# Where the MLP products stand in each step, which comes first in some steps, and a second home for the spectrum's activation

## The chip, the cores and the metric

The kernel runs on one core of one Trainium2 chip. The metric is the device time of one execution in microseconds (us); everything is fp32. A core has five engines that run side by side and meet at semaphores: TensorE (PE, matrix products; PEld is its loading of weights), VectorE (DVE), ScalarE (ACT), GpSimd (POOL) and SyncE (SP, which here issues DMAs). Each engine executes its own instructions strictly in program order, so a wait holds up everything behind it on that engine.

## The reference, cut to what matters

The input is 4 images of 64 channels and 128 x 128 pixels. Four layers follow one another: a box convolution, an AFNO stage of four blocks, and two more box convolutions. The change touches the AFNO stage alone. One of its blocks is:

```
xn = layernorm(x over channels)
xf = rfft2(xn, norm="ortho")
o1 = relu(xf times complex w1 + b1)         # 64 x 64 complex, for each frequency
o2 = o1 times complex w2 + b2               # zero where |real| and |imag| are both <= 0.01
x  = x + irfft2(o2)
h  = gelu(layernorm(x) @ mw1 + mb1)         # 64 -> 256
x  = x + (h @ mw2 + mb2)                    # 256 -> 64
```

## The kernel before, in words

The AFNO stage is the function `afno_layers`. One block on one image is a **run**; there are 16 (4 images by 4 blocks), two images alternating, so that the Fourier part of run n+1 is computed while run n's MLP goes on. A run's time is a **period** of 16 **steps** (q = 0 to 15; n counts periods from -2 to 16, and the first two have no MLP yet). Each engine's program is one loop over `periods()`; the order inside a step is written out by hand for each engine, and it is this order that the change rewrites.

**The MLP.** A step handles one block of 8 rows (1024 pixels of 64 channels), numbered Q = 16n + q, in five products on PE: `turn(Q+1)`, four transposes (L1734) of the normalised rows that POOL made (`normalise`, L1270); `mlp_up(Q, 0)` and `mlp_up(Q, 1)` (L1714), each two products with 64 contraction rows that run side by side in the two halves of the array, into the PSUM tile `wide`; `mlp_down(Q-1)` (L1725), products with 64 output columns, also side by side, into `result`; and `turn_back(Q-2)` (L1740), four transposes into the same `result`. Between them ACT runs `operand` (L1545, copies the transposes), `gelu(Q, j)` (L1539, empties `wide`) and `mlp_delta` (L1552, adds the bias), and DVE runs `residual` (L1428). `wide` has one buffer, so each up product waits for the gelu before it:

```
pe.wait_ge(s_hid, HC * i + j)        # L1711, in mlp_up(i, j): every earlier gelu is done
```

**The Fourier parts.** A step has four slots (s = 0 to 3), 64 in a period; `parts(n, q, s, ...)` calls on every engine what the slot holds:

- slots 3, 7, 17, 18: inverses 4 to 7 of run n (PE L1642 and L1646, 8 rows and their mirror rows each). ACT copies the odd half into the one buffer `odd` (L1495), DVE adds (L1366, L1367, L1371), POOL subtracts (L1258); ACT's copy of inverse j waits for POOL's work on inverse j-1;
- slots 19 to 22 (step 4's last, step 5's first three): the forward transform of run n+1, 16 groups of channels, four to a slot (PE L1660; DVE and ACT copy alternate groups into `g`, L1126 to L1129, L1382 and L1502);
- slots 23 to 41 (steps 5 to 10): the spectrum, 17 chunks of frequencies in a pipeline. Chunk t passes `dft_h` (PE L1689, 8 instructions of 128 columns), a copy to `xf` (ACT L1526), the first mixing product (PE L1680, 512 columns), relu into `o1` (ACT L1519), the second mixing product (PE L1671, 8 instructions), then bias, magnitude and comparison on DVE (L1397, L1414, L1417) and the masking on POOL (L1312). In slot t PE runs L1671 for chunk t-2, L1680 for t-1, L1689 for t. The first of them waits until the whole of `g` is there, last of all a memset of DVE (L1390) behind ACT's last copy;
- slots 44 to 47 (step 11): the backward transform, 16 groups (PE L1704); slots 48, 49, 51, 53: inverses 0 to 3 of run n+1.

**The statistics.** For the layer norms each step sums one strip of 16 rows: ACT squares it (`square`, L1573), DVE sums strip and squares (`sum_up`, L1445 and L1447), and the reciprocal root is 12 small DVE instructions (`root`, L985 to L1005). POOL makes the next run's input from it (`next_y`, L1282; `fold`, L1293 and L1295).

A step's order on PE is, before: `mlp_up(Q, 0)`, slot 0, `turn_back`, `turn`, slot 1, `mlp_up(Q, 1)`, slot 2, `mlp_down(Q-1)`, slot 3 (in step 11 slot 0 comes behind `turn`). ACT's, DVE's and POOL's follow it. A slot without parts is empty.

## Time and profile before

| | us |
|---|---|
| median of 3 runs | 3581.37 |
| lowest and highest | 3580.07, 3583.23 |
| the profiled execution | 3576.51 |
| its span in the trace | 3574.7 |
| PE busy | 3260.3 (91%) |
| DVE busy | 2413.1 (68%) |
| ACT busy | 2210.3 (62%) |
| POOL busy | 1648.1 (46%) |

The span is the time from the first to the last recorded instruction. Busy times are unions over an engine's instructions; PE's are pipelined and their ends modelled, so that on PE the distance from one start to the next says more than a duration. A wait is shown as the idle time before an instruction, with the instruction that released it.

### The profile page before, as it was taken

The page shows a single profiled execution, that of the slowest core. Times are in us where ns is not written, and L with a number is a line of the kernel's source. Part 1 is how long each engine was busy: PE and PEld are TensorE (multiplying, and loading weights), DVE is VectorE, ACT ScalarE, POOL GpSimd, SP SyncE. Part 2 cuts the span into 40 slices and gives each one's busy share as a digit, 9 for nine tenths or more (in the row PEclk, how much of TensorE's full clock was granted, in tenths as well). Part 3 has the DMA queues.
Part 4 walks back from the last instruction along what each step waited for, and adds up shares of the span by engine and source line. Part 5 has one row for each costly group of instructions (what it writes and reads, how often), then busy time and mean ns, then how long its engine had stood idle before and what let it go on. Part 6 is the DMA issues. An engine that isn't in the chain of part 4 may idle for free. (4 is left out here: it accounts for less than half of the span.)

```text
span 3574.7 us, 52777 instructions
## 1 busy us (share of the span) xinstructions
PE 3260.3 (91%) x18285; PEld 1965.9 (55%) x18285; DVE 2413.1 (68%) x4148; ACT 2210.3 (62%) x3477; POOL 1648.1 (46%) x1389
## 2 busy tenths in 40 slices
PE   6946699999999999998999999999999999979689
PEld 2735364647464646464646464646464646334257
DVE  4956676767676676666666767676767665636677
ACT  3954466666666666667666666666656565646468
POOL 4445545464645454545454545555454543210242
PEclk7968899999999999999999999999999999989889
DMA  9850001010101010313120101111111111356898
GB/s 326 273 183 24 30 31 65 31 65 31 65 30 65 30 65 30 118 48 142 48 89 31 65 30 65 36 65 41 55 42 54 42 54 42 138 193 188 265 301 239
DMA packets 250280, 334.08 MB, mean 93 GB/s; under 512 B 22305, under 2 KB 195617, under 8 KB 242609
## 3 DMA queue, kind: packets, MB, share of 16 engines
q1 hardware_dynamic: 241664, 315.29, 26.0%
q0 software_dynamic: 7904, 15.57, 1.6%
q8 instruction: 144, 2.36, 0.3%
q14 instruction: 104, 0.84, 0.1%
q10 hardware_dynamic: 464, 0.02, 0.0%
HBM read 188.06 MB, written 142.74 MB: 93 GB/s over the span
## 5 line engine op out<-in xcount | busy, mean ns | idle before, releaser
L1539 ACT ACTIVATE images<-a_wide,a_up_b 128x1024 f32<-128x1024 f32 x512 | 569.4, 1112 | 187.9 <-PE a_wide L1714 186.5
L1714 PE MATMUL a_wide<-images 64*128 64x512 f32 x2048 | 579.7, 641 | 37.1 <-ACT images L1539 36.4
L1312 POOL TENSOR_TENSOR images<-a_o,a_mag 128x256 f32<-128x256 f32 (+1 forms) x512 | 360.8, 731 | 401.7 <-DVE a_mag L1417 401.7
L1725 PE MATMUL a_result<-images 128*64 128x512 f32 x2048 | 495.9, 604 | 31.9 <-DVE images L1428 31.7
L1270 POOL TENSOR_TENSOR images<-images,a_stat 128x512 f32<-128x512 f32 x256 | 268.2, 1049 | 520.4 <-DVEq L1462 503.3
L1397 DVE TENSOR_TENSOR a_o<-a_bank,a_mix_b 128x512 f32<-128x512 f32 (+1 forms) x272 | 181.1, 666 | 266.8 <-PE a_bank L1671 260.8
L1689 PEld LDWEIGHTS a_bank<-a_dft_h,a_g 128*128 128x128 f32 x2080 | 272.4, 191 | 129.0 <-issue 129.0
L1671 PEld LDWEIGHTS a_bank<-a_mix,a_o 128*128 128x128 f32 x2080 | 252.8, 191 | 149.7 <-issue 130.9
L1519 ACT ACTIVATE a_o<-a_bank,a_mix_b 128x512 f32<-128x512 f32 (+2 forms) x272 | 181.7, 668 | 202.9 <-PE a_bank L1680 202.9
L1671 PE MATMUL a_bank<-a_mix,a_o 128*128 128x128 f32 x2080 | 298.0, 285 | 5.4 <-DVE a_o L1397 3.2
L1725 PEld LDWEIGHTS a_result<-images 128*64 128x64 f32 x2048 | 128.0, 136 | 313.5 <-issue 290.5
L1447 DVE TENSOR_REDUCE a_stat<-a_sq 128x16 f32<-128x1024 f32 x240 | 290.3, 1210 | 9.4 <-ACT a_sq L1573 8.3
L1258 POOL TENSOR_TENSOR images<-images,a_odd 128x512 f32<-128x512 f32 (+1 forms) x128 | 161.6, 1262 | 288.4 <-DVE images L1367 279.4
L1660 PE MATMUL a_bank<-dft_w,images 128*128 128x128 f32 x2048 | 246.6, 279 | 48.1 <-POOL images L1295 46.1
L1552 ACT ACTIVATE images<-a_result,a_down_b 128x512 f32<-128x512 f32 x256 | 175.8, 687 | 185.4 <-PE a_result L1725 185.1
L1714 PEld LDWEIGHTS a_wide<-images 64*128 64x128 f32 x2048 | 157.3, 185 | 238.9 <-issue 202.6
L1445 DVE TENSOR_REDUCE a_stat<-images 128x16 f32<-128x1024 f32 x232 | 281.3, 1212 | 4.8
L1660 PEld LDWEIGHTS a_bank<-dft_w,images 128*128 128x128 f32 x2048 | 236.0, 193 | 83.7 <-POOL images L1295 46.1
L1428 DVE TENSOR_TENSOR images<-a_result,images 128x512 f32<-128x512 f32 x256 | 175.3, 685 | 156.0 <-PE a_result L1740 155.9
L1689 PE MATMUL a_bank<-a_dft_h,a_g 128*128 128x128 f32 x2080 | 277.3, 275 | 1.8 <-DVE a_g L1390 1.8
L1680 PE MATMUL a_bank<-a_xf,a_mix_fold 128*128 128x512 f32 (+1 forms) x544 | 270.0, 578 | 0.8 <-ACT a_xf L1526 0.8
L1573 ACT ACTIVATE a_sq<-images 128x1024 f32<-128x1024 f32 x216 | 227.5, 1053 | 66.5 <-DVE a_stat L1447 42.8
(203 smaller groups left out, 6064.3 us busy)
## 6 DMA issues: line engine op xcount, KB each, us to landing
rows<-images SPq DMA_DIRECT2D x112, 512.0 KB, 2.8
images<-rows SPq DMA_DIRECT2D x105, 512.0 KB, 4.2
box_xc<-in_x SPq DMA_DIRECT2D x16, 1024.0 KB, 16.3
box_x<-in_x SPq DMA_DIRECT2D x64, 256.0 KB, 4.4
turned<-box_o SPq DMA_DIRECT2D x64, 256.0 KB, 3.5
images<-turned SPq DMA_DIRECT2D x16, 1024.0 KB, 12.3
planes<-box_work SPq DMA_DIRECT2D x64, 256.0 KB, 3.3
box_xc<-planes SPq DMA_DIRECT2D x16, 1024.0 KB, 19.3
```

The source lines that it names most:

```text
L1270: G.tensor_tensor(rows(y2[:, i % 2]), x[:, row:row + HB], r[:, :, None].broadcast_to([P, HB, C]), ALU.mult).then_inc(s_y2, 1)
L1312: ins = G.tensor_tensor(y[n % 2][:, :, to].rearrange("p c k -> p k c"), o2[:, j % 3, lo:4, r], mask[:, lo:4], ALU.mult)
L1445: V.tensor_reduce(stat[:, 0, r % SETS, kind - 1, u * SH:(u + 1) * SH], strip, AX.X, ALU.add)
L1447: V.tensor_reduce(stat[:, 1, r % SETS, kind - 1, u * SH:(u + 1) * SH], squares_of(r, kind, u), AX.X, ALU.add).then_inc(s_sq_read, 1)
L1539: A(hidden[:, i % 2, j], wide[:], ACT.Gelu, bias=up_b2[:, l, j:j + 1]).then_inc(s_hid, 1)
L1573: A(squares_of(r, kind, u), strip, ACT.Square).then_inc(s_sq, 1)
L1660: mm = M(bank[i % 4][:, c * P:(c + 1) * P], y[n % 2][:, 4 * i + c, :], dft_w[:], start=True, stop=True)
L1671: mm = M(bank[3][:, k * P:(k + 1) * P], o1[:, k * P:(k + 1) * P], mix2[:, l], start=True, stop=True)
L1680: M(bank[2][:, 0:cols], mix1_fold[:, l], xf[:, 0:cols], start=True, stop=True).then_inc(s_mix1, 1)
L1689: mm = M(bank[0][:, k * P:(k + 1) * P], g[:, first_kw(t) + k].rearrange("p r c -> p (r c)"), dft_h[:], start=True, stop=True)
L1714: mm = M(wide[:, half * BANK:(half + 1) * BANK], up_fold[cs, l, j * P:(j + 1) * P], yc[cs, i % 2], start=True, stop=True)
L1725: mm = M(result[half * C:(half + 1) * C, :], down[:, l, j, :], hidden[:, i % 2, j, half * BANK:(half + 1) * BANK], start=j == 0, stop=j == ...
```

## The change

It is in `afno_layers` alone, and takes out and adds no arithmetic; the 16 MLP blocks, 17 chunks and 8 inverses of a run stay.

- PE's MLP products of a step stand together, as `mlp_up(Q, 1)`, `mlp_down(Q-1)`, `mlp_up(Q+1, 0)`, behind the slot that `window_after(q)` names: slot 3, but slot 2 in steps 4 and 12, slot 1 in step 5 (where `mlp_up(Q+1, 0)` alone comes behind slot 3). ACT's `gelu(Q, 1)` and `mlp_delta(Q-1)` move to the same place; `gelu(Q, 0)` stays first in the step.
- Slot 0 comes ahead of the transposes in steps 5, 6, 10 and 12 (`SLOT_FIRST`), else behind them.
- In a spectrum slot PE runs chunk t-2's second mixing product last, not first. Its input, the relu's output, has two homes: `o1` for even chunks and the buffer `odd` for odd ones, with waits that keep it apart from the inverses' use of `odd`.
- DVE's two sums of a strip stand in two slots, one each; step 1's root moves from slot 1 to slot 2.

```diff
 FORWARD_SLOT, SPECTRUM_SLOT, BACKWARD_SLOT = 19, 23, 44
+SLOT_FIRST = (5, 6, 10, 12)
 NEXT_SLOTS = (48, 49, 51, 53)
+def window_after(q):
+    return {4: 2, 5: 1, 12: 2}.get(q, 3)
...
+        def o1_of(j):
+            return odd[:].rearrange("p h c -> p (h c)") if j % 2 else o1[:]
...
@@ DVE: the step
-                    parts(n, q, 0, inverse, forward, spectrum, backward)
+                    if q in SLOT_FIRST:
+                        parts(n, q, 0, inverse, forward, spectrum, backward)
                     if 0 <= Q - 2 < BLOCKS * RUNS:
                         residual(Q - 2)
+                    if q not in SLOT_FIRST:
+                        parts(n, q, 0, inverse, forward, spectrum, backward)
...
+                    late = 3 if q == 5 else 2 if q % 4 == 3 and fresh(n) else 1
                     for s in range(1, 4):
                         parts(n, q, s, inverse, forward, spectrum, backward)
-                        if s == (3 if q == 5 or q % 4 == 3 and fresh(n) else 1):
-                            for strip in (strips_at(n, 12)[1:] if q == 13 else []) + strips_at(n, q)[:1]:
-                                sum_up(*strip)
+                        strips = (strips_at(n, 12)[1:] if q == 13 else []) + strips_at(n, q)[:1]
+                        if s == late:
+                            for strip in strips[:-1]:
+                                sum_up(*strip, 0)
+                                sum_up(*strip, 1)
+                        if s - late in (0, 1):
+                            for strip in strips[-1:]:
+                                sum_up(*strip, s - late)
...
-                            if q == 1 and s == 1:
+                            if q == 1 and s == 2:
                                 root(r, range(ROOT_STEPS))
@@ ACT: inverse, spectrum
+                    if j == 0:
+                        act.wait_ge(s_mix2, N_CHUNK * (n + 1) - 1)
...
-                        if j >= 1:
-                            act.wait_ge(s_mix2, before + j)
+                        if before + j >= 2:
+                            act.wait_ge(s_mix2, before + j - 1)
+                        if j == 1 and n:
+                            act.wait_ge(s_x_up, INVERSES * n)
...
-                        A(o1[:, first:cols], bank[2][:, first:cols], ACT.Relu, bias=mix1_b[:, l:l + 1]
+                        A(o1_of(j)[:, first:cols], bank[2][:, first:cols], ACT.Relu, bias=mix1_b[:, l:l + 1]
@@ ACT: the step
-                    mlp = 0 <= Q < BLOCKS * RUNS
-                    if mlp:
+                    if 0 <= Q < BLOCKS * RUNS:
                         gelu(Q, 0)
-                    parts(n, q, 0, inverse, forward, spectrum, backward)
+                    if q in SLOT_FIRST:
+                        parts(n, q, 0, inverse, forward, spectrum, backward)
                     if 0 <= Q + 1 < BLOCKS * RUNS:
                         operand(Q + 1)
-                    if q != 12 and not (q % 4 == 3 and fresh(n)):
-                        for strip in strips_at(n, q):
-                            square(*strip)
-                    parts(n, q, 1, inverse, forward, spectrum, backward)
-                    if mlp:
-                        gelu(Q, 1)
-                    if q == 12:
-                        for strip in strips_at(n, q)[:1]:
-                            square(*strip)
...
-                    parts(n, q, 2, inverse, forward, spectrum, backward)
-                    if 0 <= Q - 1 < BLOCKS * RUNS:
-                        mlp_delta(Q - 1)
-                    parts(n, q, 3, inverse, forward, spectrum, backward)
...
+                    for s in range(4):
+                        if s or q not in SLOT_FIRST:
+                            parts(n, q, s, inverse, forward, spectrum, backward)
+                        if s == 0 and q != 12 and not (q % 4 == 3 and fresh(n)):
+                            for strip in strips_at(n, q):
+                                square(*strip)
+                        if s == 1 and q == 12:
+                            for strip in strips_at(n, q)[:1]:
+                                square(*strip)
...
+                        if s == window_after(q):
+                            if 0 <= Q < BLOCKS * RUNS:
+                                gelu(Q, 1)
+                            if 0 <= Q - 1 < BLOCKS * RUNS:
+                                mlp_delta(Q - 1)
...
@@ PE: spectrum(n, t): the block of chunk t - 2 (L1665 to L1673) moves behind the one of chunk t
+                    j = t - 2
+                    if 0 <= j < N_CHUNK:
+                        pe.wait_ge(s_o1, before + j + 1)
+                        if j >= 1:
+                            pe.wait_ge(s_o2, before + j)
+                        for k in range(chunk(j)):
+                            mm = M(bank[3][:, k * P:(k + 1) * P], o1_of(j)[:, k * P:(k + 1) * P], mix2[:, l],
+                                   start=True, stop=True)
+                        mm.then_inc(s_mix2, 1)
@@ PE: the step
-                    mlp = 0 <= Q < BLOCKS * RUNS
-                    if mlp:
-                        mlp_up(Q, 0)
-                    if q != BACKWARD_SLOT // 4:
+                    if q in SLOT_FIRST:
                         parts(n, q, 0, inverse, forward, spectrum, backward)
                     if 0 <= Q - 2 < BLOCKS * RUNS:
                         turn_back(Q - 2)
                     if 0 <= Q + 1 < BLOCKS * RUNS:
                         turn(Q + 1)
-                    if q == BACKWARD_SLOT // 4:
-                        parts(n, q, 0, inverse, forward, spectrum, backward)
-                    parts(n, q, 1, inverse, forward, spectrum, backward)
-                    if mlp:
-                        mlp_up(Q, 1)
-                    parts(n, q, 2, inverse, forward, spectrum, backward)
-                    if 0 <= Q - 1 < BLOCKS * RUNS:
-                        mlp_down(Q - 1)
-                    parts(n, q, 3, inverse, forward, spectrum, backward)
+                    for s in range(4):
+                        if s or q not in SLOT_FIRST:
+                            parts(n, q, s, inverse, forward, spectrum, backward)
+                        if s == window_after(q):
+                            if 0 <= Q < BLOCKS * RUNS:
+                                mlp_up(Q, 1)
+                            if 0 <= Q - 1 < BLOCKS * RUNS:
+                                mlp_down(Q - 1)
+                        if s == max(window_after(q), 3 if q == 5 else 0) and 0 <= Q + 1 < BLOCKS * RUNS:
+                            mlp_up(Q + 1, 0)
```

## Rows read from the trace of the kernel before

Steps 0 to 6 below are of period 4, steps 12 and 14 of period 3.

**Rows 1.** The page: span, and the granted TensorE clock by slice.

```profile
span 3574.7 us, 52777 instructions
...
PEclk7968899999999999999999999999999999989889
```

**Rows 2.** Busy times of each engine in two stretches.

```profile
core 0: us, PE busy (x) PEld busy (x) DVE busy (x) ACT busy (x) POOL busy (x), PEclk, DMA share, GB/s
...
1166.00:1249.00 83.00, 83.00 (x508) 55.83 (x507) 58.98 (x112) 51.84 (x83) 38.12 (x44) 1.00 0.09 33
1298.40:1474.70 176.30, 171.00 (x975) 103.13 (x973) 123.36 (x215) 110.37 (x163) 91.05 (x77) 1.00 0.14 49
```

**Rows 3.** Timeline (start, us), PE around one up product in step 6.

```profile
1178.99 1.06 PE L1689 MATMUL a_bank<-a_dft_h,a_g 128*128 128x128 f32 x8
1179.88 0.60 PE L1740 MATMUL a_result<-ident,images 128*128 128x128 f32 x4
...
1181.84 1.05 PE L1689 MATMUL a_bank<-a_dft_h,a_g 128*128 128x128 f32 x8
1182.83 1.13 PE L1714 MATMUL a_wide<-images 64*128 64x512 f32 x4
1183.88 1.16 PE L1671 MATMUL a_bank<-a_mix,a_o 128*128 128x128 f32 x8
1184.88 1.02 PE L1680 MATMUL a_bank<-a_xf,a_mix_fold 128*128 128x512 f32 x2
```

**Rows 4.** Timeline, steps 0 to 2: PE's waits, and DVE beside POOL.

```profile
1123.42 1.13 PE L1714 MATMUL a_wide<-images 64*128 64x512 f32 x4 [0.28 <-ACT images L1539]
...
1133.45 1.06 POOL L1270 TENSOR_TENSOR images<-images,a_stat 128x512 f32<-128x512 f32 x1
1133.49 1.10 DVE L985 SCALAR_TENSOR_TENSOR a_stat<-a_stat 128x64 f32<-128x64 f32 x1
...
1140.26 1.94 PE L1725 MATMUL a_result<-images 128*64 128x512 f32 x8 [1.15 <-DVE images L1428]
```

**Rows 5.** Timeline, step 12 and, in the last row, step 14.

```profile
1097.97 1.94 PE L1725 MATMUL a_result<-images 128*64 128x512 f32 x8
1098.08 1.11 ACT L1539 ACTIVATE images<-a_wide,a_up_b 128x1024 f32<-128x1024 f32 x1
1098.34 0.69 DVE L1371 TENSOR_TENSOR images<-a_bank,images 128x512 f32<-128x512 f32 x1
...
1099.10 1.05 ACT L1573 ACTIVATE a_sq<-images 128x1024 f32<-128x1024 f32 x1
...
1099.83 1.12 PE L1642 MATMUL a_bank<-a_g,a_idft_e 128*128 128x512 f32 x2
...
1112.92 1.94 PE L1725 MATMUL a_result<-images 128*64 128x512 f32 x8 [0.88 <-DVE images L1428]
```

**Rows 6.** Timeline, step 4: the last two inverses and what follows.

```profile
1155.58 1.94 PE L1725 MATMUL a_result<-images 128*64 128x512 f32 x8
1155.78 1.31 POOL L1258 TENSOR_TENSOR images<-images,a_odd 128x512 f32<-128x512 f32 x1
...
1157.19 0.60 ACT L1495 ACTIVATE a_odd<-a_bank 128x512 f32<-128x512 f32 x1 [2.29 <-POOL images L1258]
```

**Rows 7.** Timeline, end of step 5: last forward group to the spectrum's first slot.

```profile
1175.31 1.94 PE L1725 MATMUL a_result<-images 128*64 128x512 f32 x8
...
1176.90 0.17 DVE L1390 MEMSET a_g<- 1x128 f32 x1 [0.82 <-ACT a_g L1502]
...
1177.22 0.46 PE L1689 MATMUL a_bank<-a_dft_h,a_g 128*128 128x128 f32 x2
```

**Rows 8.** Timeline, step 6: ACT in the spectrum's third slot.

```profile
1181.45 1.05 ACT L1573 ACTIVATE a_sq<-images 128x1024 f32<-128x1024 f32 x1
...
1183.11 0.61 ACT L1526 ACTIVATE a_xf<-a_bank 128x512 f32<-128x512 f32 x1
```

**Rows 9.** One line's instructions (min/median/max ns): the mask's comparison on DVE.

```profile
L1417 DVE TENSOR_SCALAR a_mag<-a_mag x272: 194/294/1940, 320.5 to 3019.5; 128x256 f32<-128x256 f32 x128, 128x64 f32<-128x64 f32 x8
```

More of the change, by code:

```diff
@@ L1428, in residual, with sum_up @@
                     V.tensor_tensor(x[:, row:row + HB], rows(result), x[:, row:row + HB], ALU.add).then_inc(s_res, 1)
-                def sum_up(r, kind, u):
+                def sum_up(r, kind, u, part):
                     if kind == 1:
                         n, k = divmod(r + 1, SETS)
-                        dve.wait_ge((s_x, s_x_up)[u], INVERSES * n + 2 * k + 2)
                         row = strip_row(k, u)
@@ L1438, in sum_up @@
                         n -= 2
-                        if fresh(n):
+                        strip = strip_of(n, k, u)
+                    to = stat[:, part, r % SETS, kind - 1, u * SH:(u + 1) * SH]
+                    if part == 0:
+                        if kind == 1:
+                            dve.wait_ge((s_x, s_x_up)[u], INVERSES * n + 2 * k + 2)
+                        elif fresh(n):
                             dve.wait_ge(s_stage, 2 * (SETS * fresh_count(n) + k) + u + 1)
@@ L1442, in sum_up @@
                             dve.wait_ge(s_res, BLOCKS * n + 4 * k + 2 * u + 2)
-                        strip = strip_of(n, k, u)
-                    i = squares_before(r, kind, u)
-                    V.tensor_reduce(stat[:, 0, r % SETS, kind - 1, u * SH:(u + 1) * SH], strip, AX.X, ALU.add)
-                    dve.wait_ge(s_sq, i + 1)
-                    V.tensor_reduce(stat[:, 1, r % SETS, kind - 1, u * SH:(u + 1) * SH], squares_of(r, kind, u), AX.X, ALU.add
-                                    ).then_inc(s_sq_read, 1)
+                        V.tensor_reduce(to, strip, AX.X, ALU.add)
+                    else:
+                        dve.wait_ge(s_sq, squares_before(r, kind, u) + 1)
+                        V.tensor_reduce(to, squares_of(r, kind, u), AX.X, ALU.add).then_inc(s_sq_read, 1)
                 def root(r, js):
@@ L1512, in spectrum @@
                         act.wait_ge(s_mix1, before + j + 1)
-                        if j >= 1:
-                            act.wait_ge(s_mix2, before + j)
+                        if before + j >= 2:
+                            act.wait_ge(s_mix2, before + j - 1)
+                        if j == 1 and n:
+                            act.wait_ge(s_x_up, INVERSES * n)
                         first = 0
                         if j == 1:
-                            A(o1[:, 0:1], bank[2][:, 0:1], ACT.Relu, bias=mix1_b0[:, l:l + 1])
+                            A(o1_of(j)[:, 0:1], bank[2][:, 0:1], ACT.Relu, bias=mix1_b0[:, l:l + 1])
                             first = 1
-                        A(o1[:, first:cols], bank[2][:, first:cols], ACT.Relu, bias=mix1_b[:, l:l + 1]
+                        A(o1_of(j)[:, first:cols], bank[2][:, first:cols], ACT.Relu, bias=mix1_b[:, l:l + 1]
                           ).then_inc(s_o1, 1)
@@ L1598, in _ @@
-                    parts(n, q, 1, inverse, forward, spectrum, backward)
-                    if mlp:
-                        gelu(Q, 1)
-                    if q == 12:
-                        for strip in strips_at(n, q)[:1]:
-                            square(*strip)
-                    if q % 4 == 3 and fresh(n):
-                        if n + 2 < RUNS:
-                            fill_stage(n, q // 4, 0)
-                        for strip in strips_at(n, q):
-                            square(*strip)
@@ L1609, in _ @@
-                    parts(n, q, 2, inverse, forward, spectrum, backward)
-                    if 0 <= Q - 1 < BLOCKS * RUNS:
-                        mlp_delta(Q - 1)
-                    parts(n, q, 3, inverse, forward, spectrum, backward)
-                    if q == 12:
-                        for strip in strips_at(n, q)[1:]:
-                            square(*strip)
+                    for s in range(4):
[7 more added lines that the diff above has]
+                                square(*strip)
+                        if s == 1 and q % 4 == 3 and fresh(n):
+                            if n + 2 < RUNS:
+                                fill_stage(n, q // 4, 0)
+                            for strip in strips_at(n, q):
+                                square(*strip)
+                        if s == window_after(q):
[3 more added lines that the diff above has]
+                                mlp_delta(Q - 1)
+                        if s == 3 and q == 12:
+                            for strip in strips_at(n, q)[1:]:
+                                square(*strip)
@@ L1664, in spectrum @@
                     before, l = N_CHUNK * n, layer_of(n)
-                    j = t - 2
-                    if 0 <= j < N_CHUNK:
-                        pe.wait_ge(s_o1, before + j + 1)
-                        if j >= 1:
-                            pe.wait_ge(s_o2, before + j)
-                        for k in range(chunk(j)):
-                            mm = M(bank[3][:, k * P:(k + 1) * P], o1[:, k * P:(k + 1) * P], mix2[:, l],
-                                   start=True, stop=True)
-                        mm.then_inc(s_mix2, 1)
                     j = t - 1
```

2 lines of the change are left out of this document (added).

## The prediction, made before the changed kernel had run

> **What bounds the kernel now.** I read the page first. Its span is 3574.7 us [rows 1]; sixteen runs of 176.3 us [rows 2] are 79% of it, all in the loop that is changed. Then the busy times by stretch. In steps 5 to 10 PE is busy 83.00 of 83.00 us; over a whole run of 16 steps it is idle for 5.3 of 176.3 us, at a granted clock of 1.00 throughout, which is the upper of its two levels [rows 2]. So PE's program is the bound, and steps 5 to 10 have no wait to lose. Two things can change a run: what PE's instructions cost in their new order, and which waits come up where an instruction has lost the work that stood between it and its producer. I read both from the timelines.
>
> **What is saved, 1: changes of shape.** Look at starts, not durations [rows 3]. Eight 128-column instructions take 0.89 us ahead of a transpose (1178.99 to 1179.88), 0.99 ahead of an up product (1181.84 to 1182.83) and 1.00 behind one (1183.88 to 1184.88). A visit to the half-array products thus costs 0.10 + 0.11 = 0.21 us of switching. Before, a run has 33 visits: 16 `mlp_up(Q, 1)`, 10 `mlp_up(Q, 0)` that follow a filled slot 3, 7 `mlp_down` that follow a filled slot 2. After, it has 17 (one in each step, two in step 5). 16 x 0.21 = **-3.3 us a run**.
> The Trainium skill, "TensorE: Matmul & The Clock Gate", Part 3, The mechanism, has a rule that speaks against this: weight loads overlap running products only where their row groups differ. By it a full-array product would expose its load behind another full one too, and a merged visit would save nothing. The rows disagree: the eight full ones follow each other at 0.11 us though each loads its own weights. I go by the rows and keep the rule as a rival.
>
> **What is saved, 2: waits.** In rest steps `mlp_up(Q, 1)` waits 0.28 us (0.35 with the modelled tail) for `gelu(Q, 0)`, as only the transposes stand between [rows 4]. In steps 0 and 1 the inverse of slot 3 now stands there, four 512-column instructions, more than covers 0.35: -0.35 each. Step 2's down product waits 1.15 us for a residual that DVE reaches behind the root and inverse 5. That DVE chain starts earlier now, and the root's first instruction, 1.10 us where the others take 0.23, as it ran beside a POOL instruction that ended at 1134.51 [rows 4], is half relieved; but PE comes earlier as well: -0.3 net. Together **-1.0 us a run**. Steps 2, 3, 13, 14 and 15 keep their order on PE.
>
> **What is lost: waits that lose their cover.** PE executes in order, and `mlp_up(Q+1, 0)` now stands directly behind `mlp_down(Q-1)`, so `gelu(Q, 1)` must be done when that ends.
> - Step 12. ACT's square of the new strip now stands ahead of `gelu(12, 1)`. It needs inverse 1's L1371, which ends at 1098.34 + 0.69 = 1099.03. Square to 1100.15 (1.05), gelu to 1101.26 (1.11), a semaphore: 1101.3. The down product ends at 1099.83 [rows 5]. **+1.5.** Inverse 2 is queued behind it on PE, and inverse 3's odd half then sits on ACT behind square, gelu, operand and square. DVE's four sums and the residual that step 14's down product already waits 0.88 for [rows 5] follow that: **+0.5** (an estimate from these durations; between 0 and 1).
> - Step 4. `gelu(4, 1)` now stands behind ACT's copy of inverse 7, which waits 2.29 us for POOL and ends at 1157.19 + 0.60 = 1157.79. Gelu to 1158.90, semaphore: 1159.0. The down product starts at 1155.58 and takes 1.86 (as in rows 5), less 0.1 to 0.2 for the visits saved: done at 1157.3 [rows 5, 6]. **+1.7**, and the whole forward transform is queued behind.
> - Step 5. From the end of the last forward group, 1175.31, to the first spectrum product, 1177.22, pass 1.91 us of copies and a memset, at present exactly filled by the down product [rows 7]. It moves two slots earlier; nothing else stands there. **+1.9.** The relu's second home and chunk t-2's later place do not help: this wait is for `g`.
> - Step 6. In the spectrum's third slot ACT has operand, square, two relus and the copy to `xf`, done at 1183.11 + 0.61 = 1183.72 [rows 8]. PE is through with that slot at 1182.7 [rows 3]; before, an up product stood behind it, now the next mixing product that needs `xf`. **+1.1.**
> Sum of the four places: **+6.7 us a run**.
>
> **At nothing, or bounded.** Chunk t-2's product last in its slot: PE has no wait there now [rows 2], so more time for the relu brings nothing; its cover is the slot's other two products. The second home adds waits on ACT that are long past; without that cover an odd chunk's relu would be late by an inverse. In steps 7 to 9 four slots follow each other without the MLP between. There DVE's comparison, 0.29 us as a rule but up to 1.94 beside POOL [rows 9], can delay the bias addition that the next chunk's product waits for, which has about 1 us to spare. From below 0 (four slots in which it falls well), from above 1.94 - 0.29 - 1.0 = 0.65 in each of four steps, 2.6 a run; I take **+0.2**, near the lower end, since the median is the short one. DVE's split sums shorten what stands ahead of an addition; priced in the same 0.2. DMAs are not moved: the reloads' waits start from POOL's work, whose order is unchanged.
>
> **Sum.** -3.3 - 1.0 + 6.7 + 0.2 = +2.6 us a run, 15 runs with MLP and a following spectrum: +39. Run 15 gains its two short waits and the last step 14 has no stall to deepen; where runs 6 to 8 stage fresh images their longer gelu waits in steps 0 and 1 are covered too: -3 together. **+36 us.** Against the profiled execution's own 3576.5 us that is 3612.5; the median of the runs is 4.9 above that execution, so 3617.5, rounded 3618.
>
> **Rivals.**
> *The delays are absorbed (faster).* PE idles 5.3 us a run already [rows 2], for DVE and POOL, in steps 14, 2 and 4. Were those chains not to move with PE, the delays of steps 12 to 14 (2.0) and 4 (1.7) would vanish in them: -3.3 - 1.0 + 3.0 = -1.3 a run, 3561 us. It decides from 2.6 of these 3.7 us absorbed. For it: DVE and POOL are busy 70% and 52% of the run [rows 2]. Against it: DVE's chain in step 14 begins with inverses that PE itself issues late. 0.15.
> *Two of the four waits are shorter* than read (the square of step 12 earlier, the copies of step 5 quicker): +0.2 a run, 3584 us. 0.09.
> *Dense spectrum slots stall on DVE*: the upper end, +2.4 more a run, 3654 us. 0.09.
> *Merging saves no switching:* loads are exposed either way; +3.3 more a run, 3667 us. The page's rule above gives this. 0.04.
> That the change does not do what it says is no case of its own: engines execute in program order.
>
> **How the numbers follow.** 0.63 is left for the forecast; its own range, from each term's bounds (0.5 around step 14, 0.3 around each of the other waits, 0 to 1 for the slots), is 3597 to 3645. Faster: the first rival, with 0.01 of the second, 0.16. Within 0.2% (7 us, about what a measurement of this kernel can tell from no change): most of the second, 0.06. Slower: 0.78. The range 3582 to 3655 leaves out the first rival and the last.
>
> **What would show it.** Right: the timeline of a run has PE waits before `mlp_up(13, 0)` (ACT gelu, 1.5), before `mlp_up(5, 0)` (gelu, 1.7), before the first L1689 in step 5 (DVE memset, 1.9), before L1680 in step 6 (ACT `xf`, 1.1), and turn_back to turn_back in steps 7 and 8 is 0.4 us shorter; a run takes 178.9 us. Wrong: PE idle in a run stays below 5.3 + 3.3 us, or eight full instructions beside a stretch still take 1.0 where they should take 0.89.

## The result and the profile after

The changed kernel takes 3663.47 us (median of 4 runs, 3658.91 to 3665.04) against 3581.19 for the kernel before beside it: ratio 1.0227, 95% interval 1.0209 to 1.0245. It is 82 us slower, where +36 and at most 3655 us were forecast. The direction and the four named waits were right; the sum was less than half of the loss.

The page of the changed kernel: span, busy times, granted clock by slice, and the groups that answer to the MLP and spectrum products of before (behind the second bar: idle time just before the group, and what ended it).

```profile
span 3663.2 us, 52776 instructions
...
PE 3257.9 (89%) x18285; PEld 1977.8 (54%) x18285; DVE 2416.8 (66%) x4148; ACT 2205.3 (60%) x3477; POOL 1650.3 (45%) x1389
...
PEclk7968899999999999999999999999999999989889
...
L1742 PE MATMUL a_wide<-images 64*128 64x512 f32 x2048 | 585.0, 646 | 80.4 <-ACT images L1566 77.8
...
L1708 PE MATMUL a_bank<-a_dft_h,a_g 128*128 128x128 f32 x2080 | 282.4, 279 | 29.3 <-DVE a_g L1400 29.3
L1699 PE MATMUL a_bank<-a_xf,a_mix_fold 128*128 128x512 f32 (+1 forms) x544 | 287.1, 610 | 17.9 <-ACT a_xf L1553 17.8
...
L1732 PE MATMUL a_bank<-a_dft_hi,images 128*128 128x128 f32 x2048 | 235.3, 277 | 8.9 <-POOL images L1322 8.9
```

Every engine is as busy as it was, so no work was added. TensorE's idle time grew, and the page already says where: 80.4 us before the up products, nearly all for `gelu` (L1566), 29.3 before the first spectrum product for the memset (L1400), 17.9 for the copy to `xf` (L1553), 8.9 for the masks (L1322). The slices of granted clock look as before [rows 1]; a tenth of a slice is too coarse for what follows.

The windows view answers to [rows 2]: one typical run (run 5), run 6 (the first that stages fresh images), and a stretch of 3.4 us at the end of step 5 of run 4.

```profile
core 0: us, PE busy (x) PEld busy (x) DVE busy (x) ACT busy (x) POOL busy (x), PEclk, DMA share, GB/s
1327.30:1507.50 180.20, 169.19 (x973) 102.95 (x972) 123.78 (x215) 110.12 (x163) 91.13 (x77) 1.00 0.14 47
1507.50:1699.50 192.00, 173.46 (x975) 104.73 (x973) 123.16 (x215) 122.96 (x171) 93.67 (x78) 0.98 0.23 87
...
1202.80:1206.20 3.40, 3.40 (x11) 1.90 (x12) 2.98 (x8) 1.64 (x3) 0.00 (x0) 0.50 0.02 5
```

A typical run is 180.2 us, not 176.3 and not the forecast 178.9. TensorE is idle for 11.0 of it, against 5.3 before [rows 2], and busy for 169.2 against 171.0. Run 6 is 192.0. And the third stretch has a granted clock of 0.50, the lower of the two levels (1.2 GHz), which the kernel before never shows between 422 and 3165 us.

Measured from one transpose back of a block to the next (us, run 3; the bounds of a step are the starts of L1740 before and L1768 after):

```
step       0     1     2     3      4      5      6      7      8      9    10     11    12    13    14    15    sum
before  7.27  7.28  6.58  5.36  17.37  13.94  15.35  16.47  16.02  15.13  6.02  21.68  8.59  6.73  6.31  6.21 176.30
after   6.73  6.73  6.34  5.37  18.65  15.80  13.42  16.21  15.76  17.62  6.09  21.79  9.92  6.88  6.76  6.21 180.27
```

Steps 6 and 9 are to be read together with their neighbours, since a slot moved from the one to the other: steps 6 to 9 take 62.97 before and 63.01 after.

The timeline of run 3 at the four places that were named (start, us, engine and line; in brackets the idle time before and what ended it): step 12, step 4, step 5, step 6.

```profile
1121.24 1.10 ACT L1566 ACTIVATE images<-a_wide,a_up_b 128x1024 f32<-128x1024 f32 x1
...
1122.48 1.13 PE L1742 MATMUL a_wide<-images 64*128 64x512 f32 x4 [1.36 <-ACT images L1566]
...
998.69 0.60 ACT L1520 ACTIVATE a_odd<-a_bank 128x512 f32<-128x512 f32 x1 [3.86 <-POOL images L1268]
999.18 1.11 ACT L1566 ACTIVATE images<-a_wide,a_up_b 128x1024 f32<-128x1024 f32 x1
1000.43 1.13 PE L1742 MATMUL a_wide<-images 64*128 64x512 f32 x4 [1.59 <-ACT images L1566]
...
1021.88 0.46 PE L1708 MATMUL a_bank<-a_dft_h,a_g 128*128 128x128 f32 x2 [1.83 <-DVE a_g L1400]
...
1028.43 1.12 PE L1699 MATMUL a_bank<-a_xf,a_mix_fold 128*128 128x512 f32 x2 [0.79 <-ACT a_xf L1553]
```

1.36 for 1.5, 1.59 for 1.7, 1.83 for 1.9, 0.79 for 1.1: each wait stands where it was put, for the producer that was named.

**Three losses that no step of the prediction has.** First, the granted clock. It is 0.50 at eleven places of the MLP stage (479, 660, 1203, 1534, 1698, 1718, 1889, 1909, 1950, 2312 and 2855 us), for 3.4 us each, at 1534 for twice that. Six of them lie in step 5 (of runs 0, 1, 4, 8, 10 and 13), the others in runs 6 and 7 and at the start of run 8. The timeline at 1202 us shows a fall that follows the wait of 1.83:

```profile
1202.29 0.46 PE L1708 MATMUL a_bank<-a_dft_h,a_g 128*128 128x128 f32 x2 [1.83 <-DVE a_g L1400]
...
1202.68 2.01 PE L1742 MATMUL a_wide<-images 64*128 64x512 f32 x4
...
1205.21 1.53 PE L1708 MATMUL a_bank<-a_dft_h,a_g 128*128 128x128 f32 x8
```

Four up products take 2.01 us instead of 1.13, eight spectrum products 1.53 instead of 1.06. Step 5 is 17.42 us long where it falls within the step, 15.80 where it does not: 1.6 us. Taken at that price throughout (an estimate), the twelve cost some 19 us.

Second, the runs that stage fresh images: run 6 went from 181.0 to 192.0 us, run 7 from 180.9 to 190.8, run 8 from 176.3 to 184.0, where a typical one went up by 4.0. The timeline of step 3 of run 6:

```profile
1530.73 1.97 ACT L1611 ACTIVATE a_stage<-images 128x1024 f32<-128x1024 f32 x1 [1.53 <-POOL images L1292]
1532.74 1.06 ACT L1600 ACTIVATE a_sq<-a_stage 128x1024 f32<-128x1024 f32 x1
1533.70 1.10 ACT L1566 ACTIVATE images<-a_wide,a_up_b 128x1024 f32<-128x1024 f32 x1
...
1534.94 2.08 PE L1742 MATMUL a_wide<-images 64*128 64x512 f32 x4 [3.10 <-ACT images L1566]
```

ScalarE's copy to the stage waits for GpSimd and then takes 1.97 us, the square follows, and only then comes `gelu(3, 1)`, for which TensorE has now to wait (3.10 us); the clock goes to the lower level at 1533.9, during this wait, and stays there for 6.8 us.

Third, a small one in the dense slots (step 6, run 3). The weights of a second mixing product are loaded 0.11 us ahead of it, those of the first only 0.05 ahead, since their load too is held by the wait for `xf`, which ScalarE finishes at 1031.08:

```profile
1030.17 0.97 PEld L1717 LDWEIGHTS a_bank<-a_mix,a_odd 128*128 128x128 f32 x8
1030.28 1.06 PE L1717 MATMUL a_bank<-a_mix,a_odd 128*128 128x128 f32 x8
...
1030.48 0.60 ACT L1553 ACTIVATE a_xf<-a_bank 128x512 f32<-128x512 f32 x1 [0.20 <-PE a_bank L1708]
...
1031.13 0.30 PEld L1699 LDWEIGHTS a_bank<-a_xf,a_mix_fold 128*128 128x128 f32 x2
1031.18 1.08 PE L1699 MATMUL a_bank<-a_xf,a_mix_fold 128*128 128x512 f32 x2
```

The two products take 1.08 instead of 1.02 us together. Ten such pairs lie in steps 6 to 9 of a run. With the MLP products between two slots that wait was over in time.

### The profile page after: what moved, and what is told of

Read it like the earlier page. It is cut to its first block and busy times, and to the rows that moved or that the text cites. A ratio compares the mean times of both kernels' runs of the same rounds, so it can differ in the third digit from the quotient of the medians.

```text
span 3663.2 us, 52776 instructions
## 1 busy us (share of the span) xinstructions
PE 3257.9 (89%) x18285; PEld 1977.8 (54%) x18285; DVE 2416.8 (66%) x4148; ACT 2205.3 (60%) x3477; POOL 1650.3 (45%) x1389
## 5 line engine op out<-in xcount | busy, mean ns | idle before, releaser
L1566 ACT ACTIVATE images<-a_wide,a_up_b 128x1024 f32<-128x1024 f32 x512 | 569.5, 1112 | 242.5 <-PE a_wide L1742 242.5
L1742 PE MATMUL a_wide<-images 64*128 64x512 f32 x2048 | 585.0, 646 | 80.4 <-ACT images L1566 77.8
L1322 POOL TENSOR_TENSOR images<-a_o,a_mag 128x256 f32<-128x256 f32 (+1 forms) x512 | 360.7, 731 | 404.7 <-DVE a_mag L1427 404.7
L1708 PE MATMUL a_bank<-a_dft_h,a_g 128*128 128x128 f32 x2080 | 282.4, 279 | 29.3 <-DVE a_g L1400 29.3
L1699 PE MATMUL a_bank<-a_xf,a_mix_fold 128*128 128x512 f32 (+1 forms) x544 | 287.1, 610 | 17.9 <-ACT a_xf L1553 17.8
L1732 PE MATMUL a_bank<-a_dft_hi,images 128*128 128x128 f32 x2048 | 235.3, 277 | 8.9 <-POOL images L1322 8.9
L1732 PEld LDWEIGHTS a_bank<-a_dft_hi,images 128*128 128x128 f32 x2048 | 232.3, 194 | 12.8 <-POOL images L1322 12.8
L1527 ACT ACTIVATE a_g<-a_bank 64x252 f32<-64x252 f32 (+3 forms) x512 | 166.6, 374 | 89.6 <-PE a_bank L1688 84.2
```

The source lines that it names most:

```text
L1322: ins = G.tensor_tensor(y[n % 2][:, :, to].rearrange("p c k -> p k c"), o2[:, j % 3, lo:4, r], mask[:, lo:4], ALU.mult)
L1566: A(hidden[:, i % 2, j], wide[:], ACT.Gelu, bias=up_b2[:, l, j:j + 1]).then_inc(s_hid, 1)
L1699: M(bank[2][:, 0:cols], mix1_fold[:, l], xf[:, 0:cols], start=True, stop=True).then_inc(s_mix1, 1)
L1708: mm = M(bank[0][:, k * P:(k + 1) * P], g[:, first_kw(t) + k].rearrange("p r c -> p (r c)"), dft_h[:], start=True, stop=True)
L1732: mm = M(bank[i % 4][:, c * P:(c + 1) * P], y[n % 2][:, 4 * i + c, :], dft_hi[:], start=True, stop=True)
L1742: mm = M(wide[:, half * BANK:(half + 1) * BANK], up_fold[cs, l, j * P:(j + 1) * P], yc[cs, i % 2], start=True, stop=True)
```

## The experiments

Times are medians on the same chip as their own kernel before (3577 to 3579 us); "window" is the number of the slot behind which a step's MLP products stand. The letter and digit in brackets is the name by which the expectations call a kernel.

**1 (a1). Step 5's memset covered again** (the changed kernel):

```diff
-    return {4: 2, 5: 1, 12: 2}.get(q, 3)
+    return {4: 2, 5: 2, 12: 2}.get(q, 3)
```

> The changed kernel with the stretch of step 5 one slot later (up 1 and down behind the last forward slot). Theory (each wait is local, and the granted clock's twelve short falls in the MLP stage come where PE idles long): the 1.83 us wait for DVE's memset in step 5 goes in 15 runs (-27 us), and with it the six falls that lie in step 5 (1.6 us each, -10): about 3626 us, step 5 of every run 14.0 us. Rival 1 (the falls come from the sparse stretch of steps 2 to 4 as a whole): the wait goes, the falls stay: 3636. Rival 2 (ACT is behind in the forward transform and needs the pause of the MLP products there): new waits for ACT's copies to g inside step 5, at most 1 us gained in each run, 3650 or more.

3618.83 us, ratio 1.0117 (1.0101 to 1.0132): 40 us less than the change, each against its own kernel before. Step 5 has no wait left; it is 13.74 instead of 15.80 us long in all runs but 6 and 7 (14.97). Its windows row in run 3:

```profile
999.50:1013.20 13.70, 13.70 (x102) 10.56 (x101) 11.27 (x29) 11.18 (x29) 0.00 (x0) 1.00 0.10 39
```

15 x 2.06 = 31 us come from the step itself, nearly all of it the wait. All falls of the clock in step 5 are gone with it; five places are left, all in runs 6 to 8. So those falls need the wait.

**2 (a2). `gelu(Q, 1)` ahead of the square in step 12 and of the copy of inverse 7 in step 4** (ScalarE's order alone):

```diff
+def early_gelu(n, q):
+    return q in (4, 12)
...
+                        if s == 1 and early_gelu(n, q) and 0 <= Q < BLOCKS * RUNS:
+                            gelu(Q, 1)
...
-                            if 0 <= Q < BLOCKS * RUNS:
+                            if 0 <= Q < BLOCKS * RUNS and not early_gelu(n, q):
                                 gelu(Q, 1)
```

> The changed kernel with ACT's gelu(Q, 1) ahead of the square in step 12 and ahead of inverse 7's copy in step 4; PE's order as changed. Theory: PE's waits of 1.36 (step 12), 0.14 (13) and 0.45 more (14) go, and of step 4's 2.67 us the 1.6 that are not the transposes' wait for POOL: -3.5 us in 15 runs, -53, 3611 us. Rival (the chain through POOL and DVE sets these steps, not ACT's order): step 4's 1.6 us turn into a wait of the forward transform for inverse 7 and step 14 stays at 6.76: -1.5 us a run, 3641.

3613.57 us, ratio 1.0104 (1.0089 to 1.0120). Step 12 goes from 9.92 to 8.49, step 4 from 18.65 to 16.98 with only its old wait for GpSimd left: 3.1 us a run, 47 in 15. Step 5 keeps its wait of 1.83 us in every run, but the clock falls there in only two (4 and 12). Steps 13 and 14 stay at 6.88 and 6.76, so their +0.15 and +0.45 do not follow from step 12's wait, as the prediction had it.

**3 (a3). The same in the staging steps alone**: `early_gelu` true for `q in (3, 15) and fresh(n)`.

> The changed kernel with ACT's gelu(Q, 1) ahead of the staging copy (2 us) and the square in steps 3 and 15 of the runs that stage a fresh image. Theory: what these runs lose more than the others is that their gelu stands behind 3 us of staging: steps 3 and 15 of runs 6 and 7 return from 9.5 and 10.0 to 7.3 and 7.6 us, with the step after and some falls of the clock: -10 to -16 us, 3650. Rival (they lose by steps 2, 7, 9, 13, and by the clock): under 4 us, 3660.

3654.49 us, ratio 1.0220 (1.0204 to 1.0235). Run 6 goes from 192.0 to 186.8 us, run 7 from 190.8 to 187.8, run 8 from 184.0 to 181.4, some 11 us in the profile. Its timeline of step 3 of run 6, with the gelu ahead of the copy and TensorE's product behind it without a wait:

```profile
1526.71 1.11 ACT L1571 ACTIVATE images<-a_wide,a_up_b 128x1024 f32<-128x1024 f32 x1 [0.82 <-PE a_wide L1749]
1527.72 1.97 ACT L1616 ACTIVATE a_stage<-images 128x1024 f32<-128x1024 f32 x1
1528.47 1.13 PE L1749 MATMUL a_wide<-images 64*128 64x512 f32 x4
```

By the medians, each against its own kernel before, the gain is about 5 us, less than the 10 to 16 that were expected. The profile shows more because the profiled execution of the change took 1.6 us more than its median and the one here 4.1 less. The clock falls at 7 places here, 5 of them in step 5.

**4 (a4). All three together, and step 6's products behind slot 1** (to give `xf` its cover back): windows `{4: 2, 5: 2, 6: 1, 12: 2}`, `early_gelu` in steps 4 and 12 and in the staging steps.

> All three edits, and in step 6 the stretch behind slot 1 in place of slot 3, where PE waited 0.79 us for the copy to xf. Theory (the waits are separate and add): 3663 - 37 - 53 - 12 - 13 = 3548 us, faster than the kernel before by 33, since only the saved switches (3.3 us a run) and the covered waits of steps 0 to 2 remain. Rival (a wait taken away comes up again at the next place, as DVE and POOL bound steps 0 to 4): half of it, about 3600, slower than before.

3555.48 us, ratio 0.9937 (0.9923 to 0.9950): faster than before. A typical run is 174.1 us, step 6 is 12.46 without a wait, and three falls of the clock are left (1491, 1665 and 1849 us). So the four waits, ScalarE's order in the staging steps and the falls of the clock cost 104 us together (1.0227 less 0.9937 of the time before), more than the whole loss, and under them lies the gain of the merged products.

**5 (c1). The first up product of block 13 behind slot 3** (in kernel 4):

```diff
-                        if s == max(window_after(q), 3 if q == 5 else 0) and 0 <= Q + 1 < BLOCKS * RUNS:
+                        if s == max(window_after(q), 3 if q in (5, 12) else 0) and 0 <= Q + 1 < BLOCKS * RUNS:
```

> a4_all with mlp_up(13, 0) of step 12 behind slot 3, that is behind inverse 2, as before the change. Theory (the 0.14 us in step 13 and 0.45 us of step 14 come from inverse 2 standing 1.06 us later on PE, since ACT's and DVE's rest of steps 13 and 14 hangs on it): both go and one visit is added (0.21), step 12 8.6 to 8.7 us, step 13 6.73, step 14 6.31: -0.4 us a run, about 3549 against a4's 3555. Rival (they come from DVE's sums being split over two slots): steps 13 and 14 stay at 6.88 and 6.76, the visit costs 0.2: 3558.

3543.52 us, ratio 0.9904 (0.9887 to 0.9920), the fastest kernel here together with the second of number 12, and 12 us less than kernel 4 where 6 were expected; the other half is in runs 6 to 8. Steps 13 and 14 return to 6.73 and 6.31, step 12 is 8.59 instead of 8.49: the +0.6 of these two steps come from the early place of `mlp_up(13, 0)`. In the staging runs step 13 is 7.63 instead of 8.76, and between 422 and 3130 us the clock is never granted at the lower level. Its windows rows, run 3 and run 7:

```profile
939.96:1113.80 173.84, 168.74 (x974) 102.73 (x972) 121.66 (x215) 110.22 (x163) 91.25 (x77) 1.00 0.15 49
1641.35:1822.78 181.43, 169.96 (x972) 103.04 (x973) 120.29 (x216) 124.53 (x173) 91.21 (x77) 1.00 0.25 93
```

Run 7 of kernel 4 took 184.1.

**6 (c2). The stretch of step 8 split again** into three places, as before (in kernel 4; the helper functions `up_after` and `down_after` give slots 1 and 2 in step 8):

```diff
-                        if s == window_after(q):
-                            if 0 <= Q < BLOCKS * RUNS:
-                                mlp_up(Q, 1)
-                            if 0 <= Q - 1 < BLOCKS * RUNS:
-                                mlp_down(Q - 1)
+                        if s == up_after(q) and 0 <= Q < BLOCKS * RUNS:
+                            mlp_up(Q, 1)
+                        if s == down_after(q) and 0 <= Q - 1 < BLOCKS * RUNS:
+                            mlp_down(Q - 1)
```

> a4_all with step 8's MLP products at their three old places (up 1 behind slot 1, down behind slot 2, up 0 behind slot 3), and ACT's gelu and delta with them. It measures the switching alone: step 8 has no wait in either. Theory (a visit costs 0.21 us): two more visits, step 8 from 15.77 to 16.19 us, +6 in 15 runs, 3561; a part comes back if xf is then in time for L1699's weights (0.06 a chunk, up to 0.18): 16.01. Rival (weight loads are exposed on either side, a visit costs nothing of its own): 15.77 or less.

3554.42 us, ratio 0.9934 (0.9917 to 0.9950). Step 8 is 16.04 us in every run instead of 15.77: two visits more cost 0.27. From the starts: each visit costs 0.205 - 0.111 = 0.09 on the way in and 0.533 - 0.432 = 0.10 at the second product behind it, 0.39 for two; 0.12 of that are given back, since two first mixing products no longer have late weights (2 x 0.06). So a saved visit is worth 0.20, as forecast, but 0.14 net where the next slot's first mixing product then has late weights. The medians are too coarse for it: the expected +6 us do not show in them, as run 6 of this kernel is 2 us shorter and the clock falls at two places instead of three.

**7 (b1). The spectrum's part alone** (the kernel before with the two homes and the second mixing product last in its slot):

> The kernel before with the spectrum's part of the change alone: the relu's two homes and chunk t-2's second mixing product last in its slot; all MLP products at their old places. Theory (PE had no wait in steps 5 to 10, and the order costs only where slots follow each other directly): within 4 us of the kernel before, a few us better at most in the periods without MLP. Rival (the late weight load of the first mixing product, 0.06 us a chunk, comes with the order itself): +1 us a run, +15.

3608.69 us, ratio 1.0083 (1.0066 to 1.0100): 31 us slower, beyond both theories. Of 1.85 us a run, 1.74 are in steps 10 (7.27 for 6.02) and 11 (22.17 for 21.68); the rest is in step 6, and runs 6 and 7 lose up to 1 us more. The timeline in step 10 of run 3:

```profile
1077.87 0.22 DVE L1003 SCALAR_TENSOR_TENSOR a_stat<-a_stat 128x64 f32<-128x64 f32 x1
1078.13 0.23 DVE L1005 SCALAR_TENSOR_TENSOR a_stat<-a_stat 128x64 f32<-128x64 f32 x1
...
1078.57 0.69 DVE L1401 TENSOR_TENSOR a_o<-a_bank,a_mix_b 128x512 f32<-128x512 f32 x1 [0.21 <-DVE a_stat L1005]
...
1079.40 1.13 PE L1697 MATMUL a_bank<-a_mix,a_o 128*128 128x128 f32 x8 [1.19 <-DVE a_o L1401]
```

The bias addition (L1401) stands on VectorE behind the second half of the root (L997 to L1005), and the next product waits 1.19 us for it.

**8 (b2). The two homes without the new order** (kernel 7 with the second mixing product first again):

> Before's schedule and before's order of the spectrum's products; of the change only the two homes of the activation (o1 and odd in turn) and the waits that they need. It splits b1 (+31 us over before). Theory (the price of b1 is its order: the trace of b1 shows the second mixing product of step 10 starting 1.19 us late, behind the batch's half root on VectorE, and step 11 0.5 us longer, together 1.85 us in each of 15 runs): this kernel costs nothing, within 4 us of before. Rival (the second home costs, by ScalarE's or the inverse's new waits): 15 us or more above before.

3578.23 us, ratio 0.9997 (0.9988 to 1.0007). The second home costs nothing; the order costs the 31 us.

**9 (b4). Kernel 7 with the half root later:**

```diff
-                            if (q, s) in ((6, 1), (9, 3)):
+                            if (q, s) in ((6, 1), (10, 1)):
                                 root(r, range(ROOT_STEPS // 2, ROOT_STEPS))
```

> b1 (before's schedule, two homes, the new order) with the second half of the root on VectorE moved from slot 3 of step 9 to behind slot 1 of step 10, so that it does not stand ahead of the last chunks' sums with the bias. Theory (step 10's wait of 1.19 us comes from VectorE's queue): step 10 returns from 7.27 to about 6.1 us, 15 runs x 1.2 = 18 us less than b1, 13 us above before; step 11 keeps its 22.2 us or grows if the normalising that waits for the root is then late. Rival (the wait comes from the place of the product on TensorE alone): step 10 stays at 7.27 and the time at 31 us above before.

3658.06 us, ratio 1.0224 (1.0208 to 1.0239). Step 10 returns to 6.08 us, so its wait was VectorE's queue, as the theory had it. But step 11 is now 26.65: GpSimd's normalising (L1274) waits for the root, and the masks (L1316) stand behind it. The timeline, and the windows view to both sides of 1097.2 us:

```profile
1092.41 1.04 POOL L1274 TENSOR_TENSOR images<-images,a_stat 128x512 f32<-128x512 f32 x1 [3.13 <-DVEq L1466]
1093.41 2.79 POOL L1316 TENSOR_TENSOR images<-a_o,a_mag 128x256 f32<-128x256 f32 x4
1093.50 0.66 PE L1742 MATMUL a_turned<-ident,images 128*128 128x128 f32 x4 [0.82 <-POOL images L1274]
...
1096.25 4.04 PE L1712 MATMUL a_bank<-a_dft_hi,images 128*128 128x128 f32 x21 [2.09 <-POOL images L1316]
```

```profile
1092.10:1097.20 5.10, 2.19 (x16) 1.72 (x17) 0.17 (x1) 1.11 (x1) 4.79 (x6) 1.00 0.00 0
1097.20:1100.60 3.40, 3.40 (x18) 3.40 (x18) 0.69 (x1) 0.60 (x1) 3.40 (x2) 0.50 0.00 0
```

TensorE is busy 2.19 of 5.10 us, and then the clock is at the lower level. It falls behind these waits in 14 of 15 runs; run 7 is the one without, and its step 11 is 25.01 us long. So the 2.9 us of waiting cost 2.8 over kernel 7, and 4.5 with the fall.

**10 (b3). Before's order of the spectrum's products in kernel 4** (two homes kept):

> a4_all with the old order in a spectrum slot (chunk t-2's second mixing product first), the two homes kept. Theory (with four slots on end, the relu has only the 0.89 us of eight products as cover, and needs 0.11 + 0.69 + 0.14, more behind a square): PE waits 0.05 to 0.15 us in each slot and about 1 us in the slot behind each square, +3 to +5 us a run, 3600 to 3630. Rival (the new order brings nothing and only makes the first mixing product's weights late): -0.7 us a run, 3545.

3551.96 us, ratio 0.9925 (0.9909 to 0.9942), against 0.9937 for kernel 4: no difference, so the theory fell. The steps show two amounts that cancel. Steps 7, 8 and 9 are 0.28 longer each, steps 10 and 11 shorter by 0.06 and 0.55. The groups of TensorE over steps 7 to 9 of run 3, by shape (busy, mean ns of one), first with before's order, then kernel 4:

```profile
L1715 PE MATMUL a_bank<-a_xf,a_mix_fold 128*128 128x512 f32 x26 | 13.3, 594 | 0.0
...
L1706 PE MATMUL a_bank<-a_mix,a_odd 128*128 128x128 f32 x56 | 7.8, 282 | 0.0
L1706 PE MATMUL a_bank<-a_mix,a_o 128*128 128x128 f32 x48 | 7.0, 288 | 0.0
```

```profile
L1706 PE MATMUL a_bank<-a_xf,a_mix_fold 128*128 128x512 f32 x26 | 13.9, 618 | 0.0
...
L1724 PE MATMUL a_bank<-a_mix,a_odd 128*128 128x128 f32 x56 | 7.4, 275 | 0.0
...
L1724 PE MATMUL a_bank<-a_mix,a_o 128*128 128x128 f32 x50 | 6.7, 275 | 0.0
```

In a dense slot one product has late weights either way. In the new order it is the first mixing product (618 ns for 594), in the old the second (282 and 288 for 275), at 0.15 us a slot instead of 0.06. On the schedule of before (kernel 7) the order gained nothing here, since the MLP products lay between the slots.

**11 (a5). Before's order in the changed kernel itself** (one stretch and first slots alone):

> The changed kernel with before's order of the spectrum's products (two homes kept): the one stretch and the first slots alone. From the pair with and without the order among the improved kernels (steps 7 to 9 longer by 0.28 us each, steps 10 and 11 shorter by 0.06 and 0.55): +0.24 us a run, so within 8 us of the changed kernel, 82 to 90 us above before. Rival (the order carries a part of the loss as it did on before's schedule, 1.85 us a run): 28 us less than the changed kernel, some 55 above before.

3654.91 us, ratio 1.0212 (1.0196 to 1.0228), against 1.0227: the loss is the stretch's, and the order's 31 us do not add to it. In the changed kernel step 9's MLP products stand together behind its slot 3 (4.0 us of TensorE's time) while VectorE works on the half root. In run 3 the root ends at 1087.40, and the bias addition behind it starts at 1087.76, after 0.35 us of waiting for TensorE; in kernel 7 TensorE waited for it. A typical run is 180.2 us.

**12 (d1, d2). Kernel 5 with before's order in the spectrum's last parts**: from part 16 on, then from part 17 on.

> The fastest so far (c1: windows behind slot 2 of steps 4, 5, 12, behind slot 1 of step 6, gelu placed early in steps 4 and 12 and the staging steps, the first up product of block 13 last) with before's order of the products for the last parts of the spectrum alone (parts 16 and on). Steps 10 and 11 go back to 6.02 and 21.24 us (0.6 us a run), step 9 may lose 0.1: 15 x 0.5 = 8 us less than c1, 3536 us, ratio 0.988. Rival (the last parts' order is not what delays the backward product): c1's time, 3543 us, within 3.

3550.45 us, ratio 0.9921 (0.9908 to 0.9935), no gain on kernel 5 but a loss. Steps 10 and 11 are 6.02 and 21.24 as expected, but step 9 has a new wait of 0.88 us (18.67 for 17.62), so a run is 0.4 us longer.

> c1 with before's order of the products in the last two parts of the spectrum alone (17 and 18, those of step 10), part 16 back in the new order. d1 showed steps 10 and 11 at 6.02 and 21.24 us, and a new wait of 0.88 us in step 9, where the second mixing product of part 16 stood ahead of the first. Theory (the wait in step 9 belongs to part 16 alone, the gain in steps 10 and 11 to part 17): step 9 17.62, step 10 6.02, step 11 21.24, 0.6 us a run less than c1: ratio 0.988, 3535 us. Rival (the gain hangs on part 16's order): steps 10 and 11 at 6.08 and 21.79, c1's ratio 0.990.

3541.74 us, ratio 0.9898 (0.9881 to 0.9914), the same as kernel 5 within the intervals. Step 9 is back at 17.62 and step 10 is 6.02, but step 11 stays at 21.7. So the 0.5 us of step 11 hang mostly on part 16's order, which costs 1.05 in step 9 if it is put back; what exactly in the chain over VectorE and GpSimd hands that time on was not tried.

## Why the prediction was wrong in size and right in direction

Three terms failed: the +0.2 for the dense spectrum slots was too small, and two things stood in the sum at nothing without a reason, ScalarE's own order in the runs that stage fresh images and the granted clock.

Point by point, a typical run (us); the forecast's terms are laid on the steps in which they stand, the saved visits with them:

```
                 forecast   measured
steps 0 to 2       -1.4       -1.33
steps 12 to 14     +1.8       +1.93
steps 4 and 5      +3.0       +3.14
steps 6 to 9       -0.4       +0.04
steps 10 and 11    -0.4       +0.18
a run              +2.6       +3.97
```

- **The four waits**, +6.7, hold with 1.36, 1.59, 1.83 and 0.79 us, +0.6 in steps 13 and 14 beside them, 6.2 in all. Experiments 1, 2 and 4 took them away at their causes and got the time back. TensorE's idle time grew by 5.7 us a run, and the forecast's waits add up to the same (6.7 - 1.0). That they meet so closely is luck in part: 0.5 less in these places, 0.2 less saved in steps 0 to 2, and 0.3 in a wait that was not forecast.
- **The saved visits**, -3.3, hold at 0.20 us each by experiment 6, before the late weights below. The rival that merging saves nothing is refuted.
- **"In steps 7 to 9 four slots follow each other without the MLP between ... I take +0.2"** failed. I looked for a stall on VectorE there; none came (no wait in steps 7 to 9), but a first mixing product whose weight load is held by its own wait runs 0.06 us longer, in most slots of four steps (+0.7 to +0.9 a run). So steps 7 and 8 are 0.26 and 0.25 us shorter, not 0.4. And the backward transform starts 0.45 later behind the transposes, 0.29 of it a wait for the masks. Of the 1.35 us a run that are missing (20 us in 15 runs), 0.4 lie in steps 6 to 9, where the shorter wait of step 6 hides a part, 0.6 in steps 10 and 11, and 0.3 in the other rows of the table. The windows rows say it from the other side: TensorE's busy time fell by 1.8 us a run, where -3.3 + 0.2 was forecast.
- **"Steps 2, 3, 13, 14 and 15 keep their order on PE"**, with -3 us for runs 6 to 8 on top, failed. I read TensorE's order and not ScalarE's: where fresh images are staged, `gelu(Q, 1)` now stands behind a copy of 1.97 us and a square of 1.06, in two steps of runs 6 and 7. These three runs lost 17 us more than typical ones, where a part of the -3 was forecast; seven falls of the clock, at 1.6 each, would be 11 of it. Experiment 3 gave back 11 us of it.
- **"At a granted clock of 1.00 throughout"** was read of before and used for after without a word. No term and no rival had the clock; it cost some 8 us outside runs 6 to 8 (five falls of 1.6) and, by the same estimate, some 11 within them (seven). Experiment 1 shows that the falls in step 5 need its wait. It stays open which of the like steps get one: with the same wait there, it is 6 of 15 in the changed kernel, 2, 5 and 8 in kernels 2, 3 and 11.
- **The two estimates of detail**: step 14's +0.5 was right in size and wrong in cause (experiments 2 and 5).

Sum by runs: 15 x 3.97 = 60, the five falls outside runs 6 to 8 another 8, runs 6 to 8 another 17: 85, where 39 and -3 were forecast. Between the first and the last transpose back the two profiled executions differ by 86 us, between their spans by 88.5; the medians differ by 82.3. The 2.6 us ahead of and behind the runs were not looked into.

The range ended at 3655 because its upper ends were those of the terms that I had. Each of the three omissions alone would have stayed within it.

## What to carry to other kernels

When TensorE's work is merged into one stretch, list for every place that it leaves which wait it covered, and do so on every engine's own queue and in every kind of run, the rare ones included: here the gain (0.2 us a visit) was real and showed (-1% with kernels 5 and 12) only once each of four waits had its cover back. A wait of 2 us on a TensorE that is otherwise full is to be priced with the fall of the clock that may follow it, here 1.6 us more in six of fifteen steps. And the price of a part alone on the old schedule (31 us for the order) says little of its price in the new one (nothing).

## What the runs showed of the hardware

- The granted clock went to the lower level behind the wait of 1.83 us in six of fifteen like steps, and behind waits of 0.82 and 2.09 us with 0.7 us of transposes between them in fourteen of fifteen runs (experiment 9). In the typical runs of the changed kernel it stayed at the upper level behind 1.36 and 1.59 us in steps 12 and 4. The Trainium skill, "TensorE: Matmul & The Clock Gate", HAM oscillation, warns of waits on TensorE after which the engine starts at the lower clock. The traces agree, and show that waits as short as these can do it.
- A weight load waits with its product: where a product's wait ends late, the load starts only then, and a group of two or eight takes 0.06 to 0.10 us longer (1.08 for 1.02 and 1.16 for 1.06), with no idle time in the timeline. The mean ns of a group, kept apart by shape, shows it.
- Full-array products follow each other at 0.11 us though each loads its own weights, and a change to the half-array shape and back costs 0.09 and 0.10 us.
